# Attention and expert layer on one core: the score tiles' PSUM banks split two and four instead of three and three

## The chip, the cores and the metric

One Trainium2 chip, one of its cores. The metric is the device time of one execution of the program in microseconds (us); several runs are given, and their median is the time before. One further execution was recorded by the hardware profiler; all rows below come from it.

## What is computed

The input is x of 8 batches, 1024 tokens, width 256. The reference computes, in float32,

```python
x = x + layernorm(attention(layernorm(x)))     # 16 heads of width 16, softmax over 1024 keys
x = x + layernorm(experts(layernorm(x)))       # 16 routed experts, top 8, and one shared
```

The attention is the ordinary one: `scores = q @ k.T` for each head, a softmax over the keys, the weighted sum of v, and a projection. The change touches the attention stage alone.

## The kernel before

The program has two stages one after the other: the attention (`attention_stage`, all 8 batches) and the experts (`expert_stage`). The second starts when the first is done.

**Tiling of the attention.** Four heads make a quad. A batch has 8 steps: step s is quad s // 2 and the half s % 2 of the queries (512 of them). A step has 8 units, one for each chunk of 128 keys, so a batch has 64 units (u = 0 to 63), and the stage has 512. A unit has four score tiles of 128 keys by 512 queries, one for each head of the quad (line 302, called st here); ScalarE takes their exponentials into `probs` (line 511), and TensorE multiplies these with v into `o_bank`, eight matmul records (line 324, called PV here).

**The maxima.** The softmax needs the maximum of each query's scores over all keys before the exponentials. So TensorE computes the scores a second time, transposed, 128 queries by 512 keys (line 314, called sm here), and VectorE takes the maximum of each tile (line 578). This runs two steps ahead: the unit that works on step s also makes four sm tiles for step s + 2. The maxima are combined (line 585), transposed and written into a row of `q_stack`, so that the scores of line 302 come out with the maximum taken off.

**Row groups.** st and sm matmuls contract over 64 rows. Tiles with e = 0 use rows 0 to 63 of the array, tiles with e = 1 rows 64 to 127. Neighbours in the queue with different e run at the same time.

**The banks.** PSUM has eight banks and the stage uses all: `st_bank` three, `sm_bank` three, `o_bank`, `job_bank`. A ring is used in turn: tile n goes to bank n % 3. Before tile n is written, TensorE waits until ScalarE has read tile n - 3 (`exp_done`, line 300), and for the maxima until VectorE has (`smax_read`, line 312).

**The order of TensorE's queue** is written by hand in `batch` (lines 404 to 438). In unit U:

```python
scores(0)         # st tile 0 of unit U + 1
scores(1)
maximum(0, 0)     # sm tile, e = 0
pv(U, S, s, kc)   # waits for all four exponentials of unit U
maximum(0, 1)     # e = 1
scores(2)
maximum(1, 0)     # e = 0
scores(3)
job(kind, ...)    # if this unit has one
maximum(1, 1)     # e = 1
```

TensorE takes its queue strictly in this order. The score tiles of a unit are made one unit ahead of their PV: tiles 0 and 1 just before the PV of the unit before, tiles 2 and 3 just after it.

**Jobs.** The table `JOBS` (lines 40 to 54) gives most units one piece of other work in `job_bank`. In a full batch (1 to 6) there are 32 units with a large job: 16 halves of QK projections, 8 halves of V, 8 halves of OP (the output projection). 16 units have four transposes (OT 8, CT 4, XT 4), 8 a single small transpose (SH), and 8 have no job. Batch 0 has no CT and OP jobs, so 24 of its units are large; batch 7 has no XT, QK and V jobs, so 8 are large, and its last 16 units have no maxima either. ScalarE and VectorE read `job_bank` in the unit after (lines 515 to 518 and 668 to 671). In the first unit of a step ScalarE also copies `o_bank` to `o_sb` after its four exponentials (line 501), and that step's first PV waits for this.

**ScalarE's queue** in a unit: its four exponentials in order, each waiting for its st tile, then the copy `o_sb` in the first unit of a step, then the reading of the job. **VectorE's queue**: the reading of the job, two maxima, statistics of a layernorm in some units, two maxima.

Of the kernel before, what the change touches and what calls it, by code (L numbers as in the profile page):

```python
# [8 lines left out]
CH = 128  # L9
CHUNKS = SEQ // CH  # L10
HALF = SEQ // 2
HC = HALF // CH
# [1 line left out]
QUADS = HEADS // 4  # L14
STEPS = 2 * QUADS
UNITS = STEPS * CHUNKS
RING = 3
VW = DH + 1
EXPERTS, HID, TOPK = 16, 128, 8
ALL_E = EXPERTS + 1  # L20
# [43 lines left out]
def skipped(job, first, last):  # L64
    kind, off, i, part = job
    return off == -1 and first or off == 1 and last or last and kind == "SH" and i == STEPS
# [9 lines left out]
def attention_stage(nc, x, x1, wq, wk, wv, wo, biases, ob, ident_dram):  # L76
# [4 lines left out]
    with ctx:  # L81
        def sb(name, shape, dt=F32):
            return ctx.enter_context(nc.sbuf_tensor(name, shape, dt))

        def pb(name, shape):
            return ctx.enter_context(nc.psum_tensor(name, shape, F32))

        def sem(name):
            return ctx.enter_context(nc.semaphore(name))
# [17 lines left out]
        q_stack = [[qk_stack[q][:, p, 0, :] for p in range(2)] for q in range(QUADS)]  # L107
        k_stack = [[qk_stack[q][:, p, 1, :] for p in range(2)] for q in range(QUADS)]
# [3 lines left out]
        probs = [sb(f"probs{i}", [128, 4, HALF]) for i in range(2)]  # L112
        score_max = [sb(f"score_max{f}", [128, 4 * HC, 2]) for f in range(2)]
# [20 lines left out]
        w_raw = {n: probs[0][:, i, :].rearrange("p (k d) -> p k d", k=KD) for i, n in enumerate("qkvo")}  # L134


        st_bank = [pb(f"st_bank{i}", [128, HALF]) for i in range(RING)]
        sm_bank = [pb(f"sm_bank{i}", [128, HALF]) for i in range(RING)]
        o_bank = pb("o_bank", [128, HALF])
        job_bank = pb("job_bank", [128, 512])  # L140
        first_bank = [job_bank, o_bank]
# [24 lines left out]
        exp_done = sem("exp_done")  # L166
        pv_done = sem("pv_done")
        smax_ready = sem("smax_ready")
        smax_read = sem("smax_read")
# [120 lines left out]
        def _(pe):  # L290
            mm = nc.tensor.matmul
            before = []

            def st(U, s, kc, j, new_step):

                q, f, p, e, tile = s // 2, s % 2, j // 2, j % 2, 4 * U + j
                if new_step is not None:
                    pe.wait_ge(shift_loaded, 64 * (new_step + 1))
                if tile >= RING:
                    pe.wait_ge(exp_done, tile - RING + 1)  # L300
                rows = slice(64 * e, 64 * e + 64)
                mm(st_bank[tile % RING][:, :], k_stack[q][p][rows, kc * CH:(kc + 1) * CH],  # L302
                   q_stack[q][p][rows, f * HALF:(f + 1) * HALF], start=True, stop=True).then_inc(st_ready, 1)

            def smax(S, s, kc, half, e):

                q, f = s // 2, s % 2
                p, c = kc // HC, kc % HC
                tok = f * HALF + c * CH
                n = 32 * S + 4 * kc + 2 * half + e  # L310
                if n >= RING:
                    pe.wait_ge(smax_read, n - RING + 1)
                rows = slice(64 * e, 64 * e + 64)
                mm(sm_bank[n % RING][:, :], q_stack[q][p][rows, tok:tok + CH],  # L314
                   k_stack[q][p][rows, half * HALF:(half + 1) * HALF], start=True, stop=True).then_inc(smax_ready, 1)

            def pv(U, S, s, kc):

                q = s // 2
                if kc == 0 and not (isinstance(S, int) and S == 0):  # L320
                    pe.wait_ge(o_stored, S)
                pe.wait_ge(exp_done, 4 * U + 4)
                for j in range(4):
                    last = mm(o_bank[32 * j:32 * j + 32, :], v_quad[q][:, kc, VW * j:VW * j + 32],  # L324
                              probs[0 if kc % 2 == 0 else 1][:, j, :], start=(kc == 0), stop=(kc == CHUNKS - 1))
                last.then_inc(pv_done, 1)
# [66 lines left out]
            for S in range(2):  # L393
                for n in range(4 * CHUNKS):
                    smax(S, S, n // 4, n // 2 % 2, n % 2)
                if S == 0:
                    job("SH", 0, 0)
            for i in range(4):
                job("V", 0, i, job_bank=first_bank[(i + 1) % 2], banks=2)
            before.pop(0)  # L400
            for j in range(RING):
                st(0, 0, 0, j, 0)

            def batch(b, first, last):
                for u in range(UNITS):
                    s, kc = u // CHUNKS, u % CHUNKS
                    U, S = UNITS * b + u, STEPS * b + s
                    maxima = s + 2 < STEPS or not last
                    if kc == 0 and s % 2 == 0:
                        if maxima:  # L410
                            B2 = b if s < 6 else b + 1
                            pe.wait_ge(stack_loaded[(s // 2 + 1) % QUADS], STACK_INC * (B2 + 1))
                        pe.wait_ge(v_copied, QUADS * b + s // 2 + 1)

                    def maximum(half, e):
                        if maxima:
                            smax(S + 2, (s + 2) % STEPS, kc, half, e)

                    def scores(j):
                        if u + 1 < UNITS:  # L420
                            st(U + 1, (u + 1) // CHUNKS, (u + 1) % CHUNKS, j, S + 1 if kc == CHUNKS - 1 else None)
                        elif not last:
                            st(U + 1, 0, 0, j, S + 1)

                    if u == 0 and first:
                        st(U, s, kc, 3, None)
                    scores(0)
                    scores(1)
                    maximum(0, 0)
                    pv(U, S, s, kc)  # L430
                    maximum(0, 1)
                    scores(2)
                    maximum(1, 0)
                    scores(3)
                    if u in JOBS and not skipped(JOBS[u], first, last):
                        kind, off, i, part = JOBS[u]
                        job(kind, b + off, i, part)
                    maximum(1, 1)

            for b in range(BATCHES):  # L440
                batch(b, b == 0, b == BATCHES - 1)
# [12 lines left out]
        def _(act):  # L454
# [41 lines left out]
            def store_o(S):  # L496

                act.wait_ge(pv_done, CHUNKS * S)
                if not (isinstance(S, int) and S == 1):
                    act.wait_ge(job_ready["OT"], S - 1)  # L500
                nc.scalar.activation(o_sb[:, :], o_bank[:, :], ACT.Copy).then_inc(o_stored, 1)  # L501

            def batch(b, first, last):
                for u in range(UNITS):
                    s, kc = u // CHUNKS, u % CHUNKS
                    U, S = UNITS * b + u, STEPS * b + s
                    for j in range(4):
                        act.wait_ge(st_ready, 4 * U + j + 1)
                        if j == 0 and U >= 2:
                            act.wait_ge(pv_done, U - 1)  # L510
                        nc.scalar.activation(probs[kc % 2][:, j, :], st_bank[(4 * U + j) % RING][:, :],  # L511
                                             ACT.Exp).then_inc(exp_done, 1)
                    if kc == 0 and not (first and s == 0):
                        store_o(S)
                    if u - 1 in JOBS and not skipped(JOBS[u - 1], first, last):
                        kind, off, i, part = JOBS[u - 1]
                        if kind in ("XT", "QK", "V", "CT", "OP") and part != 0:
                            job(kind, b + off, i)

            for b in range(BATCHES):  # L520
                batch(b, b == 0, b == BATCHES - 1)
# [8 lines left out]
        def _(dve):  # L530
            v = nc.vector
# [39 lines left out]
            def reduce(S, s, kc, half):  # L571

                f = s % 2
                p, c = kc // HC, kc % HC
                for e in range(2):
                    n = 32 * S + 4 * kc + 2 * half + e
                    dve.wait_ge(smax_ready, n + 1)
                    v.reduce_max(score_max[f][:, HC * (2 * p + e) + c, half:half + 1], sm_bank[n % RING][:, :],  # L578
                                 AX_X).then_inc(smax_read, 1)

            def combine_maxima(S, f):
# [71 lines left out]
            for S in range(2):  # L653
                for kc in range(CHUNKS):
                    reduce(S, S, kc, 0)
                    reduce(S, S, kc, 1)
                if S == 0:
                    combine_maxima(0, 0)
                    job("SH", 0, 0)
# [742 lines left out]
```

## Time and profile before

| | |
|---|---|
| runs shown, us | 3030.65, 3031.05, 3024.32 (median 3030.65) |
| profiled execution's own time, us | 3024.05 |
| its span, first to last instruction, us | 3022.2 |
| TensorE matmul busy in the span | 2836.8 us (94%) |
| TensorE weight load busy | 1741.7 us (58%) |
| VectorE busy | 2276.0 us (75%) |
| ScalarE busy | 1611.8 us (53%) |
| GpSimd busy | 542.7 us (18%) |
| mean granted TensorE clock | 0.971 of full |

The busy shares are means over two unlike stages. TensorE's matmul records overlap and their ends are modelled, so 94% does not say that the array streams 94% of the time. A weight load (PEld) stands ahead of each matmul and carries its waits; the moments at which weight loads start are the sharpest marks of TensorE's progress.

### The profile page before, as it was taken

The page shows a single profiled execution, that of the slowest core. Times are in us where ns is not written, and L with a number is a line of the kernel's source. Part 1 is how long each engine was busy: PE and PEld are TensorE (multiplying, and loading weights), DVE is VectorE, ACT ScalarE, POOL GpSimd, SP SyncE. Part 2 cuts the span into 40 slices and gives each one's busy share as a digit, 9 for nine tenths or more (in the row PEclk, how much of TensorE's full clock was granted, in tenths as well). Part 3 has the DMA queues.
Part 4 walks back from the last instruction along what each step waited for, and adds up shares of the span by engine and source line. Part 5 has one row for each costly group of instructions (what it writes and reads, how often), then busy time and mean ns, then how long its engine had stood idle before and what let it go on. Part 6 is the DMA issues. An engine that isn't in the chain of part 4 may idle for free. (4 is left out here: it accounts for less than half of the span.)

```text
span 3022.2 us, 47722 instructions
## 1 busy us (share of the span) xinstructions
PE 2836.8 (94%) x17026; PEld 1741.7 (58%) x17026; DVE 2276.0 (75%) x4772; ACT 1611.8 (53%) x3079; POOL 542.7 (18%) x664
## 2 busy tenths in 40 slices
PE   5999999999999999999998389999999999999997
PEld 3433443344434433444332278888888888888886
DVE  5899999999999999899994265666665656665654
ACT  1577777777777777777777132223232322222222
POOL 4010310312203103131011311111111111111111
PEclk8899999999999999999999599999999999999999
DMA  5212343033322331333200143232322322222221
GB/s 94 38 26 40 44 78 50 30 57 44 61 40 57 50 50 33 54 44 65 44 22 15 57 132 78 75 78 74 76 69 66 74 78 78 77 75 74 78 67 53
DMA packets 120396, 180.59 MB, mean 60 GB/s; under 512 B 14160, under 2 KB 76768, under 8 KB 118112
## 3 DMA queue, kind: packets, MB, share of 16 engines
q1 hardware_dynamic: 120160, 177.55, 27.6%
q8 instruction: 136, 2.23, 0.3%
q14 instruction: 100, 0.82, 0.1%
HBM read 108.81 MB, written 17.30 MB: 42 GB/s over the span
## 5 line engine op out<-in xcount | busy, mean ns | idle before, releaser
L578 DVE TENSOR_REDUCE score_max<-sm_bank 128x1 f32<-128x512 f32 x2048 | 1306.2, 682 | 114.8 <-PE sm_bank L314 105.8
L511 ACT ACTIVATE probs<-st_bank 128x512 f32<-128x512 f32 x2048 | 1097.6, 599 | 347.3 <-PE st_bank L302 345.6
L314 PE MATMUL sm_bank<-qk_stack 64*128 64x512 f32 x2048 | 793.2, 462 | 21.6 <-DMA qk_stack<-qk_stack 10.5
L302 PE MATMUL st_bank<-qk_stack 64*128 64x512 f32 x2048 | 747.7, 449 | 21.9 <-ACT probs L511 21.0
L314 PEld LDWEIGHTS sm_bank<-qk_stack 64*128 64x128 f32 x2048 | 327.1, 187 | 575.0 <-DVE score_max L578 528.8
L1078 ACT ACTIVATE gate_act<-g_bank 128x512 f32<-128x512 f32 x272 | 162.4, 597 | 837.5 <-PE u_bank L990 837.5
L324 PE MATMUL o_bank<-probs,v_quad 128*32 128x512 f32 x4096 | 545.5, 605 | 8.6 <-ACT o_sb L501 7.3
L1244 DVE TENSOR_TENSOR gated<-gate_act,u_bank 128x512 f32<-128x512 f32 x256 | 176.0, 687 | 346.5 <-ACT gate_act L1078 346.1
L1004 PE MATMUL y_bank<-f_w_hi,h_hi 128*128 128x256 f32 x1088 | 316.8, 291 | 37.7 <-DVE h_lo L1255 37.7
L302 PEld LDWEIGHTS st_bank<-qk_stack 64*128 64x128 f32 x2048 | 307.9, 184 | 72.1 <-ACT probs L511 49.0
L1004 PE MATMUL y_bank<-f_w_hi,h_lo 128*128 128x256 f32 x1088 | 308.7, 284 | 0.0
L1004 PE MATMUL y_bank<-f_w_lo,h_hi 128*128 128x256 f32 x1088 | 307.7, 283 | 0.0
L1346 POOL TENSOR_SCALAR f_x_in<-f_x_in,f_mv,f_rstd 128x256 f32<-128x256 f32 x64 | 90.9, 1433 | 885.7 <-DVE f_rstd L1160 885.7
L1004 PEld LDWEIGHTS y_bank<-f_w_hi,h_hi 128*128 128x128 f32 x1088 | 208.6, 192 | 60.6 <-DVE h_lo L1255 51.6
L1247 DVE TENSOR_TENSOR h<-gated,cb 128x512 f32<-128x512 f32 x256 | 179.1, 700 | 59.8 <-DMA cb<-comb_dram 51.6
L990 PE MATMUL g_bank<-f_xT_hi,f_w_hi 128*128 128x512 f32 x544 | 219.0, 403 | 1.5 <-DVE gated L1244 1.5
L990 PE MATMUL g_bank<-f_xT_lo,f_w_hi 128*128 128x512 f32 x544 | 218.2, 401 | 0.0
L990 PE MATMUL g_bank<-f_xT_hi,f_w_lo 128*128 128x512 f32 x544 | 217.6, 400 | 0.0
L990 PE MATMUL u_bank<-f_xT_hi,f_w_hi 128*128 128x512 f32 x544 | 215.9, 397 | 0.0
L990 PE MATMUL u_bank<-f_xT_lo,f_w_hi 128*128 128x512 f32 x544 | 215.4, 396 | 0.0
L990 PE MATMUL u_bank<-f_xT_hi,f_w_lo 128*128 128x512 f32 x544 | 215.0, 395 | 0.0
L1004 PEld LDWEIGHTS y_bank<-f_w_hi,h_lo 128*128 128x128 f32 x1088 | 208.8, 192 | 8.4
(184 smaller groups left out, 3558.3 us busy)
## 6 DMA issues: line engine op xcount, KB each, us to landing
cb<-comb_dram SPq DMA_DIRECT2D x256, 256.0 KB, 3.9
qk_stack<-qk_parts SPq DMA_DIRECT2D x384, 128.0 KB
x_in<-in_x SPq DMA_DIRECT2D x8, 1024.0 KB, 6.2
x_res<-in_x SPq DMA_DIRECT2D x16, 512.0 KB, 3.8
x<-x_res SPq DMA_DIRECT2D x16, 512.0 KB, 2.9
f_x_in<-x SPq DMA_DIRECT2D x16, 512.0 KB, 4.0
f_x_res<-x SPq DMA_DIRECT2D x16, 512.0 KB, 7.2
out<-f_x_res SPq DMA_DIRECT2D x16, 512.0 KB, 4.9
```

Source lines behind the costliest of these rows:

```text
L302: mm(st_bank[tile % RING][:, :], k_stack[q][p][rows, kc * CH:(kc + 1) * CH], q_stack[q][p][rows, f * HALF:(f + 1) * HALF], start=True, sto ...
L314: mm(sm_bank[n % RING][:, :], q_stack[q][p][rows, tok:tok + CH], k_stack[q][p][rows, half * HALF:(half + 1) * HALF], start=True, stop=True ...
L324: last = mm(o_bank[32 * j:32 * j + 32, :], v_quad[q][:, kc, VW * j:VW * j + 32], probs[0 if kc % 2 == 0 else 1][:, j, :], start=(kc == 0), ...
L511: nc.scalar.activation(probs[kc % 2][:, j, :], st_bank[(4 * U + j) % RING][:, :], ACT.Exp).then_inc(exp_done, 1)
L578: v.reduce_max(score_max[f][:, HC * (2 * p + e) + c, half:half + 1], sm_bank[n % RING][:, :], AX_X).then_inc(smax_read, 1)
L990: last = mm(bank[:, :], w[b][:, e, col + k * HID:col + (k + 1) * HID], xT[par][a][:, k, :], start=(t == 0), stop=(t == len(steps) - 1))
L1004: last = mm(y_bank[:, c, :], h[i][a][:, c * CH:(c + 1) * CH], w[b][:, e, 2 * D:3 * D], start=(e == 0 and t == 0 and c % 2 == 0), stop=(e = ...
L1078: a_(gate_act[i][:, :], g_bank[i][:, :], ACT.Silu).then_inc(S["silu_done"], 1)
L1244: v.tensor_tensor(gated[:, :], gate_act[i][:, :], u_bank[i][:, :], ALU.mult).then_inc(S["gated_done"], 1)
L1247: v.tensor_tensor(h32[i][:, :], gated[:, :], cb[e % 4][:, :], ALU.mult).then_inc(S["h_done"], 1)
L1346: gp.tensor_scalar(x_in[:, c, :], x_in[:, c, :], mv[:, c, 0:1], rstd[:, c:c + 1], ALU.subtract, ALU.mult).then_inc(S["f_x_normed"], 1)
```

## The change

`RING = 3` becomes `ST_RING, SM_RING = 2, 4`: two banks for the tiles of the exponentials, four for those of the maxima, eight in all as before. Each wait looks back by the new number. Ahead of the first unit only two st tiles can be made, so tile 2 moves into the first unit. Nothing else is added, removed or reordered.

```diff
-RING = 3
+ST_RING, SM_RING = 2, 4
...
-        st_bank = [pb(f"st_bank{i}", [128, HALF]) for i in range(RING)]
-        sm_bank = [pb(f"sm_bank{i}", [128, HALF]) for i in range(RING)]
+        st_bank = [pb(f"st_bank{i}", [128, HALF]) for i in range(ST_RING)]
+        sm_bank = [pb(f"sm_bank{i}", [128, HALF]) for i in range(SM_RING)]
...
-                if tile >= RING:
-                    pe.wait_ge(exp_done, tile - RING + 1)
+                if tile >= ST_RING:
+                    pe.wait_ge(exp_done, tile - ST_RING + 1)
...
-                mm(st_bank[tile % RING][:, :], k_stack[q][p][rows, kc * CH:(kc + 1) * CH],
+                mm(st_bank[tile % ST_RING][:, :], k_stack[q][p][rows, kc * CH:(kc + 1) * CH],
...
-                if n >= RING:
-                    pe.wait_ge(smax_read, n - RING + 1)
+                if n >= SM_RING:
+                    pe.wait_ge(smax_read, n - SM_RING + 1)
...
-                mm(sm_bank[n % RING][:, :], q_stack[q][p][rows, tok:tok + CH],
+                mm(sm_bank[n % SM_RING][:, :], q_stack[q][p][rows, tok:tok + CH],
...
-            for j in range(RING):
+            for j in range(ST_RING):
                 st(0, 0, 0, j, 0)
...
                     if u == 0 and first:
+                        st(U, s, kc, 2, None)
                         st(U, s, kc, 3, None)
...
-                        nc.scalar.activation(probs[kc % 2][:, j, :], st_bank[(4 * U + j) % RING][:, :],
+                        nc.scalar.activation(probs[kc % 2][:, j, :], st_bank[(4 * U + j) % ST_RING][:, :],
...
-                    v.reduce_max(score_max[f][:, HC * (2 * p + e) + c, half:half + 1], sm_bank[n % RING][:, :],
+                    v.reduce_max(score_max[f][:, HC * (2 * p + e) + c, half:half + 1], sm_bank[n % SM_RING][:, :],
```

## Rows read from the trace of the kernel before

**Rows 1.** The page, the span in 40 slices: granted TensorE clock in tenths

```profile
PEclk8899999999999999999999599999999999999999
```

**Rows 2.** Waits over the whole span: us in total, times, longest

```profile
PEld sm_bank L314 <- DVE score_max L578: 528.8, 834, 1.1
...
PEld st_bank L302 <- ACT probs L511: 49.0, 111, 0.9
...
PE sm_bank L314 <- DVE score_max L578: 9.5, 30, 0.6
```

**Rows 3.** Timeline, start and length in us: a unit with a large job

```profile
849.69 0.16 PEld L324 LDWEIGHTS o_bank<-probs,v_quad 128*32 128x32 f32 x8 [0.37 <-issue]
...
851.25 1.09 ACT L511 ACTIVATE probs<-st_bank 128x512 f32<-128x512 f32 x2 [0.57 <-PE st_bank L302]
...
852.24 0.50 PE L314 MATMUL sm_bank<-qk_stack 64*128 64x512 f32 x1
852.24 0.29 PEld L302 LDWEIGHTS st_bank<-qk_stack 64*128 64x128 f32 x2
...
852.35 0.19 PEld L314 LDWEIGHTS sm_bank<-qk_stack 64*128 64x128 f32 x1
852.58 0.39 PE L314 MATMUL sm_bank<-qk_stack 64*128 64x512 f32 x1
...
852.90 0.16 PEld L324 LDWEIGHTS o_bank<-probs,v_quad 128*32 128x32 f32 x8 [0.37 <-issue]
```

**Rows 4.** Timeline: a unit with the single small transpose (SH)

```profile
840.85 0.16 PEld L324 LDWEIGHTS o_bank<-probs,v_quad 128*32 128x32 f32 x8 [0.37 <-issue]
...
841.85 0.29 PEld L302 LDWEIGHTS st_bank<-qk_stack 64*128 64x128 f32 x2
...
842.42 2.06 ACT L511 ACTIVATE probs<-st_bank 128x512 f32<-128x512 f32 x4 [0.55 <-PE st_bank L302]
...
842.72 0.18 PEld L302 LDWEIGHTS st_bank<-qk_stack 64*128 64x128 f32 x1
...
843.07 0.18 PEld L302 LDWEIGHTS st_bank<-qk_stack 64*128 64x128 f32 x1 [0.16 <-ACT probs L511]
843.13 0.18 PEld L314 LDWEIGHTS sm_bank<-qk_stack 64*128 64x128 f32 x1
...
843.56 0.16 PEld L324 LDWEIGHTS o_bank<-probs,v_quad 128*32 128x32 f32 x8 [0.25 <-ACT probs L511]
```

**Rows 5.** Timeline: the unit after it, with four transposes (OT)

```profile
845.81 0.29 PEld L302 LDWEIGHTS st_bank<-qk_stack 64*128 64x128 f32 x2
...
846.47 0.16 PEld L324 LDWEIGHTS o_bank<-probs,v_quad 128*32 128x32 f32 x8 [0.37 <-ACT probs L511]
```

**Rows 6.** Timeline: a unit (u = 1) that ends on a wait for VectorE

```profile
692.46 0.16 PEld L324 LDWEIGHTS o_bank<-probs,v_quad 128*32 128x32 f32 x8 [0.37 <-ACT probs L511]
...
695.27 0.18 PEld L314 LDWEIGHTS sm_bank<-qk_stack 64*128 64x128 f32 x1 [0.30 <-DVE score_max L578]
...
695.69 0.16 PEld L324 LDWEIGHTS o_bank<-probs,v_quad 128*32 128x32 f32 x8 [0.24 <-issue]
```

**Rows 7.** Timeline: last unit of a step (u = 23), before the copy `o_sb`

```profile
760.12 0.16 PEld L324 LDWEIGHTS o_bank<-probs,v_quad 128*32 128x32 f32 x8 [0.25 <-ACT probs L511]
...
763.32 0.16 PEld L324 LDWEIGHTS o_bank<-probs,v_quad 128*32 128x32 f32 x8 [0.65 <-ACT o_sb L501]
```

**Rows 8.** Timeline of weight loads: first PV of batches 0, 1 and 7, last PV

```profile
103.26 0.15 PEld L324 LDWEIGHTS o_bank<-probs,v_quad 128*32 128x32 f32 x7 [0.36 <-ACT probs L511]
...
294.95 0.15 PEld L324 LDWEIGHTS o_bank<-probs,v_quad 128*32 128x32 f32 x7 [0.73 <-ACT o_sb L501]
...
1478.65 0.16 PEld L324 LDWEIGHTS o_bank<-probs,v_quad 128*32 128x32 f32 x8 [0.73 <-ACT o_sb L501]
...
1659.54 0.16 PEld L324 LDWEIGHTS o_bank<-probs,v_quad 128*32 128x32 f32 x8 [1.49 <-ACT probs L511]
```

**Rows 9.** Busy us of PE, PEld, DVE, ACT, POOL near the stage's end; clock, DMA, GB/s

```profile
1615.00:1660.00 45.00, 37.12 (x212) 11.61 (x212) 5.82 (x13) 34.83 (x68) 0.00 (x0) 1.00 0.04 12
```

## The prediction, made before the changed kernel was run

> **What bounds the kernel now.** I read the page first, then the waits, then the timeline of single units.
>
> The page shows a granted TensorE clock at full (2.4 GHz) for the whole attention stage after its first slices [rows 1]. So the stage can be read with one set of durations.
>
> The waits over the span name VectorE as the great releaser: the weight load of `sm_bank` (line 314) waited 528.8 us for the maxima of line 578, ten times the 49.0 us that the weight load of `st_bank` (line 302) waited for the exponentials [rows 2]. Read alone, that asks for more `sm` banks. But the matmul row of the same tile waited for VectorE only 9.5 us [rows 2]. Most of the 528.8 us stands behind a PV, where the weight loader is idle because the array is still streaming PV; the label is only the last semaphore of the next load. So I go by whole units, from the first weight load of one PV to that of the next.
>
> *A unit with a large job* takes 852.90 - 849.69 = 3.21 us, and nothing of the last group waits: its PV follows with the releaser "issue" [rows 3]. TensorE is the bound there. *A unit with the small transpose* takes 843.56 - 840.85 = 2.71 us, and its PV starts when the fourth exponential is done: ScalarE's four start at 842.42 and take 2.06 us together, so about 0.49 us apart, and the second of them (st tile 3) ends near 842.42 + 0.49 + 0.60 = 843.51 [rows 4]. The chain is PV, 1.00 us later the loads of st 2 and 3 (841.85), 0.57 later their exponentials, then the next PV. It is the same in a unit without a job. *A unit with four transposes* takes 846.47 - 843.56 = 2.91 us [rows 5]. A few units end on VectorE: in u = 1 the last sm load came only at 695.27, and the unit took 3.23 us [rows 6]. The last unit of a step waits for the copy `o_sb` and takes 3.20 us unless its job is large [rows 7].
>
> **The change, part by part.**
>
> *Four banks for the maxima.* The wait of sm tile n now looks at the maximum of tile n - 4, one tile (about 0.6 us) further back. That removes the wait at the end of u = 1, which is 3.23 - 2.71 = 0.52 us long at most, and those like it. It can gain only where another chain does not end last.
>
> *Two banks for the exponentials.* st tile 0 of unit U + 1 now waits for the exponential of tile 2 of unit U instead of tile 1, and tile 1 waits for that of tile 3 instead of tile 2. The exponential of tile 3 is the very thing that frees the PV of unit U, and st tile 1 of unit U + 1 stands *ahead* of this PV in TensorE's strict queue. Today, in the small unit, tile 0 loads at 842.72 and tile 1 at 843.07, when the exponential of tile 2 lets it [rows 4]. With two banks tile 0 takes the slot of 843.07 (2.22 us after the PV) and tile 1 cannot load before 843.56 (2.71 after the PV), the moment at which PV itself starts today. Behind tile 1 come one sm tile at the same moment, on the other rows, and then the PV. From such a lone load to the next PV the rows have 843.56 - 843.13 = 0.43 us in the one unit and 695.69 - 695.27 = 0.42 us in the other, where no exponential was late [rows 4, 6]. So the chain gives a floor for every unit:
>
> 2.71 + 0.43 = **3.14 us**.
>
> *Large jobs.* 3.21 is above 3.14, so the floor does not bind. What could still push: today the second st load stands at 852.24 + 0.29 - 0.18 = 852.35, which is 2.66 after the PV; it must now wait until 2.71, 0.05 us. But that load is made early: the matmul that belongs to the load at 852.35 starts at 852.58, and is 0.39 us long where the one with a bare load is 0.50, so 0.11 us of a load shows when it isn't made early; 0.23 - 0.11 = 0.12 us of room against 0.05 [rows 3]. Cost zero; if the room were not there, 0.05 us each. Tiles 2 and 3 now wait for the exponentials of tiles 0 and 1: those run 851.25 to 852.34 for the pair after a PV at 849.69, and the next pair ends well before 1.1 us after the PV even behind a job's reading, so I take nothing.
>
> *Small jobs, no job, four transposes.* All go to 3.14. Those that VectorE held above that come down to it; the ones held by `o_sb` stay at 3.20.
>
> *The sum,* by batches. Batches 1 to 6 take (1478.65 - 294.95) / 6 = 197.28 us each [rows 8]. Less 32 large units at 3.21 (102.72) and two at 3.20 (6.40), 30 light units share 88.16, so 2.94 each. At 3.14 they take 94.20: +6.04, times six +36.2. Batch 0 takes 191.69: less 24 x 3.21 and four at 3.20 leaves 101.85 for 36 light units; at 3.14 it is 113.04: +11.2. Batch 7, to its last PV, takes 180.89 for 63 units: less 8 x 3.21 and five at 3.20 leaves 139.21 for 50; at 3.14 it is 157.0: +17.8. Its last units have no maxima, but the same chain of exponentials. Together **+65.2 us** for 266 light units.
>
> *The rest.* The 64 sm tiles ahead of the first unit run at the pace of VectorE, one maximum after the other, with three banks or four: nothing. The moved st tile 2 of the very first unit: below 1 us, once. The expert stage starts later and is otherwise the same: its banks are not touched. SP's loads and GpSimd's copies wait for counts of st and PV and move along with them.
>
> Against the profiled execution that is 3024.05 + 65.2 = 3089.3 us. The median of the runs shown is 6.6 us above that execution, while one of the runs is beside it; the same sum from the median is 3095.9. I take the middle, 3092.
>
> A rule speaks against my sign. Rows 2 show one gap, in front of `sm_bank`, over and over. The Trainium skill, Perfetto Trace Analysis, Optimization Strategy, says that the same gap repeating on an engine that should be saturated can mean too few PSUM buffers for the next tile; by it the bank should go where this change puts it, and the time should fall. Here the trace agrees only for units like u = 1. The sum by that rule is the first rival's.
>
> **The rivals.**
>
> *Faster.* The st waits fall inside time that is lost anyway, and the four sm banks take out VectorE's. Then each light unit comes down to what holds it without VectorE: in a full batch 15 units with transposes at 2.91 and 15 with a small job or none at 2.71, 84.3 instead of 88.2, so -3.9; about the same in the first and last batch, some -28 us: 2996. For it: the 528.8 us, and u = 1. Against it: the load of st tile 1 already waits for ScalarE with three banks [rows 4]. It decides if the exponential of tile 3 ended before the slot of tile 1, 2.36 us after the PV in the unit of four transposes (845.81 + 0.11 - 843.56) [rows 5]; it ends at 2.66. Chance 0.04.
>
> *No change.* The extra wait is there but smaller than 0.43 us, because PV can start as soon as st tile 1 is loaded, and the gain above pays the rest. With a net cost below 0.03 us for a light unit it is within 9 us: 3024 to 3040. Chance 0.04.
>
> *Slower still.* The large units have no room for the late load, and each of the 32 x 6 + 24 + 8 = 224 takes 0.05 us more: +11, 3103. Chance 0.06.
>
> *The clock.* Light units leave TensorE idle longer. If the clock fell to its lower level (1.2 GHz), the 1.00 us from PV to the next load would double: in one light unit in ten, +27 us, 3119. Against it: the last 45 us of the units, where TensorE is busy for 37.1 us only, still have a clock of 1.00 [rows 9]. The Trainium skill, TensorE: Matmul & The Clock Gate, What's actually happening, says that the throttled state is the default and activity releases it; rows 9 show that activity thinner than in full batches is enough. Chance 0.02.
>
> **How the numbers follow.** The forecast, 3.14 us for light units, has a chance of 0.84. Its own unknowns are the lone load to PV (if the 0.11 us of a bare load were hidden there as it is in a large unit, 266 x 0.11 = 29 us less, 3063) and which of the two levels of time the median shows (6.6 us). The range is 3070 to 3108: below, most of the way to the cheaper load; above, the late load in the large units. Left out are the faster and unchanged cases, the clock and part of the tails. A measurement of this kernel can tell about 0.3% (9 us) from no change. Faster by more than that 0.04, within it 0.04, slower 0.92.
>
> **What would show it.** In the changed profile: a small unit's timeline with st tile 0 loading about 2.2 us and st tile 1 about 2.7 us after the PV, the second released by the exponentials, and the next PV 0.43 later; light units all at 3.14 and hardly any shorter; large units still 3.21; waits of st loads and matmuls for ScalarE many times today's; u = 1 no longer waiting for VectorE; the last PV at about 1725 instead of 1659.54, and the expert stage as long as before. It is wrong if light units stay below 3.0, if large units grow, or if the clock in the attention stage drops below full.

## The result, and the profile after

The changed kernel takes 3092.1 us (median of 8 runs, 3088.8 to 3099.8) against 3026.5 us for the kernel before (8 runs, 3023.0 to 3031.1): a ratio of 1.0221, 95% interval 1.0208 to 1.0234. It is slower by some 66 us. The forecast was 3092, range 3070 to 3108.

The profiled execution of the changed kernel took 3098.2 us, with a span of 3096.4 us. Read it like the one before: waits, single units, then the marks of the batches. In its line numbers VectorE's maxima are L579 and the exponentials L512.

The waits over the whole span (us in total, times, longest) answer to [rows 2]:

```profile
PEld sm_bank L314 <- DVE score_max L579: 491.6, 762, 1.1
...
PEld st_bank L302 <- ACT probs L512: 146.2, 405, 1.0
...
PE st_bank L302 <- ACT probs L512: 35.8, 106, 0.8
```

The weight loads of `st_bank` wait for the exponentials three times as long as before (146.2 us against 49.0), their matmul rows 35.8 us against 21.0: more, but not the "many times" that the prediction named. The big label fell only from 528.8 to 491.6 us although its bank count grew: 415 us of it stand directly behind PVs, 0.84 us each time, where the array is streaming (416 us before).

The timeline (start and length in us) of the unit with the small transpose, the same place as [rows 4]:

```profile
872.46 0.16 PEld L324 LDWEIGHTS o_bank<-probs,v_quad 128*32 128x32 f32 x8 [0.33 <-issue]
...
874.03 1.78 ACT L512 ACTIVATE probs<-st_bank 128x512 f32<-128x512 f32 x3 [0.55 <-PE st_bank L302]
...
874.68 0.18 PEld L302 LDWEIGHTS st_bank<-qk_stack 64*128 64x128 f32 x1 [0.16 <-ACT probs L512]
...
875.16 0.18 PEld L302 LDWEIGHTS st_bank<-qk_stack 64*128 64x128 f32 x1 [0.31 <-ACT probs L512]
875.17 0.18 PEld L314 LDWEIGHTS sm_bank<-qk_stack 64*128 64x128 f32 x1
...
875.59 0.16 PEld L324 LDWEIGHTS o_bank<-probs,v_quad 128*32 128x32 f32 x8 [0.24 <-issue]
```

After the PV at 872.46 st tile 0 loads 2.22 us later and tile 1 2.70 us later, both released by ScalarE; the next PV follows the pair of loads after 0.42 to 0.43 us and ends its wait on "issue": its own exponential was done at 874.03 + 1.08 = 875.11. The unit takes 3.13 us instead of 2.71. The unit with four transposes behind it ends at 878.73, so 3.14 us instead of 2.91. The large unit after that:

```profile
878.73 0.16 PEld L324 LDWEIGHTS o_bank<-probs,v_quad 128*32 128x32 f32 x8 [0.25 <-issue]
...
881.29 0.32 PEld L302 LDWEIGHTS st_bank<-qk_stack 64*128 64x128 f32 x2
...
881.63 0.39 PE L314 MATMUL sm_bank<-qk_stack 64*128 64x512 f32 x1
...
881.95 0.16 PEld L324 LDWEIGHTS o_bank<-probs,v_quad 128*32 128x32 f32 x8 [0.34 <-issue]
```

It takes 3.22 us, against 3.21 [rows 3]. Tile 1 loads at 881.29 + 0.32 - 0.18 = 881.43, that is 2.70 after the PV, 0.04 later than before, and the early matmul of 0.39 us is still there.

The marks of the batches answer to [rows 8]:

```profile
104.61 0.20 PEld L324 LDWEIGHTS o_bank<-probs,v_quad 128*32 128x32 f32 x8 [0.44 <-ACT probs L512]
...
309.00 0.16 PEld L324 LDWEIGHTS o_bank<-probs,v_quad 128*32 128x32 f32 x8 [0.30 <-ACT o_sb L502]
...
1531.63 0.16 PEld L324 LDWEIGHTS o_bank<-probs,v_quad 128*32 128x32 f32 x8 [0.30 <-ACT o_sb L502]
...
1729.61 0.16 PEld L324 LDWEIGHTS o_bank<-probs,v_quad 128*32 128x32 f32 x8 [1.49 <-ACT probs L512]
```

| us | before | after | more | forecast |
|---|---|---|---|---|
| batch 0 | 191.69 | 204.39 | 12.7 | 11.2 |
| batches 1 to 6, together | 1183.70 | 1222.63 | 38.9 | 36.2 |
| batch 7, to its last PV | 180.89 | 197.98 | 17.1 | 17.8 |
| first to last PV | 1556.3 | 1625.0 | 68.7 | 65.2 |
| last PV to the end | 1362.7 | 1366.8 | 4.1 | 0 |

### The profile page after: what moved, and what is told of

It reads as the page before. It is cut to its first block and busy times, and to the rows that moved or that the text cites. A ratio compares the mean times of both kernels' runs of the same rounds, so it can differ in the third digit from the quotient of the medians.

```text
span 3096.4 us, 47722 instructions
## 1 busy us (share of the span) xinstructions
PE 2913.4 (94%) x17026; PEld 1773.1 (57%) x17026; DVE 2286.1 (74%) x4772; ACT 1626.8 (53%) x3079; POOL 540.3 (17%) x664
## 5 line engine op out<-in xcount | busy, mean ns | idle before, releaser
L579 DVE TENSOR_REDUCE score_max<-sm_bank 128x1 f32<-128x512 f32 x2048 | 1316.0, 683 | 169.3 <-PE sm_bank L314 164.3
L512 ACT ACTIVATE probs<-st_bank 128x512 f32<-128x512 f32 x2048 | 1112.4, 597 | 401.8 <-PE st_bank L302 388.4
L302 PE MATMUL st_bank<-qk_stack 64*128 64x512 f32 x2048 | 807.9, 459 | 37.7 <-ACT probs L512 35.8
L314 PE MATMUL sm_bank<-qk_stack 64*128 64x512 f32 x2048 | 804.6, 464 | 11.7 <-DMA qk_stack<-qk_stack 11.1
L314 PEld LDWEIGHTS sm_bank<-qk_stack 64*128 64x128 f32 x2048 | 339.9, 187 | 533.9 <-DVE score_max L579 491.6
L302 PEld LDWEIGHTS st_bank<-qk_stack 64*128 64x128 f32 x2048 | 331.3, 184 | 187.0 <-ACT probs L512 146.2
```

The source lines that it names most:

```text
L302: mm(st_bank[tile % ST_RING][:, :], k_stack[q][p][rows, kc * CH:(kc + 1) * CH], q_stack[q][p][rows, f * HALF:(f + 1) * HALF], start=True, ...
L314: mm(sm_bank[n % SM_RING][:, :], q_stack[q][p][rows, tok:tok + CH], k_stack[q][p][rows, half * HALF:(half + 1) * HALF], start=True, stop=T ...
```

## The experiments

Each edit starts from the kernel named. The runs of a group share the runs of the kernel before; ratios are to those.

### The wait alone, with the banks left as they were

```diff
-                if tile >= RING:
-                    pe.wait_ge(exp_done, tile - RING + 1)
+                back = 2 if j == 1 and tile > 3 else RING
+                if tile >= back:
+                    pe.wait_ge(exp_done, tile - back + 1)
```

> The kernel before with its three and three banks; only st tile 1 of each unit (from the second unit on) waits as if there were two banks, for the exponential of tile 3 of the unit before. Theory (this one wait, ahead of PV in TensorE's queue, is the whole cost): light units go to 3.13 to 3.14 us, large ones stay at 3.21 to 3.23, and the time is that of the changed kernel within 5 us, 3087 to 3097, ratio to before 1.020 to 1.024. Rival (the place or the sharing of the PSUM banks costs it): the time stays that of the kernel before, 3026.

Measured: 3093.2 us, ratio 1.0223 (1.0203 to 1.0242). From first to last PV 1625.1 us, the changed kernel's 1625.0. The small unit of its timeline:

```profile
873.37 0.16 PEld L325 LDWEIGHTS o_bank<-probs,v_quad 128*32 128x32 f32 x8 [0.34 <-issue]
...
875.24 0.18 PEld L303 LDWEIGHTS st_bank<-qk_stack 64*128 64x128 f32 x1
876.07 0.18 PEld L303 LDWEIGHTS st_bank<-qk_stack 64*128 64x128 f32 x1 [0.65 <-ACT probs L512]
...
876.50 0.16 PEld L325 LDWEIGHTS o_bank<-probs,v_quad 128*32 128x32 f32 x8 [0.24 <-ACT probs L512]
```

Tile 0 loads early as in the kernel before (1.87 us after the PV), tile 1 late at 2.70, and the unit takes 3.13 us. So neither the place of the banks nor their number as such costs anything that shows: one wait, once in each unit, does.

### The other three waits, and then only two of them

```diff
+                back = 2 if j != 1 and tile > 3 else RING     # first run
+                back = 2 if j > 1 and tile > 3 else RING      # second run
```

> The kernel before with three and three banks; st tiles 0, 2 and 3 wait as if there were two banks, tile 1 does not. Theory: tile 0 comes to the slot of tile 1, 2.22 us after the PV, and the PV of a small unit is freed at 2.71 all the same; tiles 2 and 3 find the exponentials of tiles 0 and 1 long done. So 3026 to 3033, ratio 1.000 to 1.002. Rival (any tightening of the ring costs, in proportion to how many waits it tightens): at least half of the 65 us, above 3058.

Measured: 3038.3 us, ratio 1.0046 (1.0033 to 1.0060). A miss, 5 us above the expected range, and the theory was too simple. The small unit:

```profile
848.04 0.16 PEld L325 LDWEIGHTS o_bank<-probs,v_quad 128*32 128x32 f32 x8 [0.37 <-issue]
...
850.25 0.19 PEld L303 LDWEIGHTS st_bank<-qk_stack 64*128 64x128 f32 x2 [0.16 <-ACT probs L512]
850.36 0.19 PEld L315 LDWEIGHTS sm_bank<-qk_stack 64*128 64x128 f32 x1
...
850.91 0.14 PEld L325 LDWEIGHTS o_bank<-probs,v_quad 128*32 128x32 f32 x6 [0.36 <-ACT probs L512]
```

Tiles 0 and 1 load together at 2.21 us. But the sm tile behind them is on the same 64 rows as tile 0 and comes one matmul later, so the way from the load to the PV is 0.66 us, not 0.43: 2.87 us instead of 2.71.

> The kernel before with three and three banks; only st tiles 2 and 3 wait as if there were two banks. The run that tightened tiles 0, 2 and 3 came out 14 us slower; its trace has small units at 2.87 us instead of 2.71, with tile 0 loaded at 2.21 and an sm tile on the same 64 rows behind it, 0.66 us to the PV. Theory: tile 0 is the whole of those 14 us, so now 3024 to 3029, ratio 0.999 to 1.001. Rival (tiles 2 and 3 cost it behind a job's reading): 3035 or more.

Measured: 3026.7 us, ratio 1.0003 (0.9989 to 1.0016). Tile 0 is what the other run paid for. Tiles 2 and 3 do cost something in one unit of a batch, u = 24, where ScalarE has both the copy `o_sb` and a job to read ahead of its exponentials:

```profile
764.87 0.16 PEld L325 LDWEIGHTS o_bank<-probs,v_quad 128*32 128x32 f32 x8 [0.65 <-ACT o_sb L502]
...
766.34 0.18 PEld L303 LDWEIGHTS st_bank<-qk_stack 64*128 64x128 f32 x1 [0.17 <-ACT probs L512]
...
768.02 0.16 PEld L325 LDWEIGHTS o_bank<-probs,v_quad 128*32 128x32 f32 x8 [0.37 <-issue]
```

Tile 3 loads 1.47 us after the PV instead of about 1.1, and the unit takes 3.15 us instead of 2.91. In the changed kernel the floor of 3.13 hides all but 0.02 of that.

### What the fourth bank of the maxima is worth

```diff
-ST_RING, SM_RING = 2, 4
+ST_RING, SM_RING = 2, 3
```

> Two banks for the exponentials, three for the maxima, one bank unused. Theory: the floor of 3.13 us is the same, and the lengthened units leave VectorE time to catch up, so the fourth bank of the maxima is worth next to nothing: 3091 to 3096, ratio 1.021 to 1.023. Rival (the fourth bank gives back some 28 us of VectorE's waits and so hides a larger loss): about 3120, ratio 1.031.

Measured: 3096.0 us, ratio 1.0234 (1.0216 to 1.0252); first to last PV 1623.7 us, 1.3 us *less* than with four. The bank bought nothing. Longer units leave VectorE time to catch up: u = 1 and u = 11, which had ended on its waits at 3.23 and 3.48 us, take 3.13 with three banks as well.

### Fewer banks for the maxima

```diff
-ST_RING, SM_RING = 2, 4
+ST_RING, SM_RING = 3, 2     # first run
+ST_RING, SM_RING = 4, 2     # second run, 3 or 4 tiles made ahead as fits
```

> Three banks for the exponentials, two for the maxima, one bank unused. Theory (what stands ahead in the strict queue decides): the third sm tile of a unit waits for the maximum of the first, which VectorE takes only 1.2 us after the PV, or 1.8 us when it reads a job first; st tile 3 is queued behind it. About half of the units lose 0.3 to 0.7 us: 3120 to 3230. Rival (VectorE has slack on average and two banks are a double buffer, which is enough): below 3050.

> The split the other way round: four banks for the exponentials, two for the maxima. Theory: the waits of the maxima's tiles cost what they cost with three and two banks, and the fourth bank of the exponentials frees a tile that is not late, so within 5 us of that kernel, 3120 to 3230. Rival (the change was the wrong way round, and ScalarE needed the bank): faster than before, below 3020.

Measured: 3239.1 us, ratio 1.0704 (1.0677 to 1.0732), and 3232.9 us, ratio 1.0695 (1.0679 to 1.0711). Both are a little above the range, and 6 us apart where 5 was said; the waits are nearly the same in both. The stretch ahead of the first unit, whose 64 sm tiles go through the same two banks, is a part that the range had left out: the first PV comes at 115.74 and 114.57 us instead of 103.26. Two lines of the waits of the first:

```profile
PEld sm_bank L314 <- DVE score_max L578: 785.3, 1351, 1.3
...
PE sm_bank L314 <- DVE score_max L578: 89.2, 275, 0.8
```

The matmul rows of `sm_bank` waited 9.5 us before [rows 2]; here it is 89.2. Half the units were expected to lose; in the trace even units without a job take 3.30 us instead of 2.73, so nearly all of them lose. Only the last units of batch 7, which have no maxima, stay at 2.67 us. A unit of the first run, from its PV to the third sm tile, with st tile 3 behind it:

```profile
791.07 0.16 PEld L324 LDWEIGHTS o_bank<-probs,v_quad 128*32 128x32 f32 x8 [0.24 <-ACT probs L511]
...
792.54 0.18 PEld L314 LDWEIGHTS sm_bank<-qk_stack 64*128 64x128 f32 x1 [0.28 <-DVE score_max L578]
792.54 0.18 PEld L302 LDWEIGHTS st_bank<-qk_stack 64*128 64x128 f32 x1
```

The pair loads 1.47 us after the PV and waits for VectorE, as the theory had it; in a unit of the kernel before it is 1.11 us. The maxima need their third bank. That a fourth bank for the exponentials is worth anything beside two of theirs is not shown: the two ratios lie 0.0009 apart, well inside their intervals.

### The length of an exponential

The changed kernel with shorter exponentials for tiles 2 and 3:

```diff
+                        cols = 384 if j > 1 and U > 1 else 512
-                        nc.scalar.activation(probs[kc % 2][:, j, :], st_bank[(4 * U + j) % ST_RING][:, :],
+                        nc.scalar.activation(probs[kc % 2][:, j, 0:cols], st_bank[(4 * U + j) % ST_RING][:, 0:cols],
```

> The changed kernel, but from the third unit on the exponentials of st tiles 2 and 3 take 384 of the 512 queries; the last 128 columns of these tiles are left out. Theory (the fourth exponential sets the floor): each of the two is about 0.1 us shorter, so light units fall from 3.134 to about 2.93 us, those with transposes no lower than 2.91; large units stay at 3.21 to 3.23; some 50 us less in all, 3035 to 3050. Rival (the banks' place or TensorE's own work sets it, ScalarE is busy only 53%): no change, 3092.

Measured: 3033.8 us, ratio 1.0031 (1.0013 to 1.0049), 1 us below the range.

```profile
845.20 0.16 PEld L324 LDWEIGHTS o_bank<-probs,v_quad 128*32 128x32 f32 x8 [0.37 <-issue]
...
846.76 0.87 ACT L513 ACTIVATE probs<-st_bank 128x384 f32<-128x384 f32 x2 [0.54 <-PE st_bank L302]
...
847.68 0.18 PEld L302 LDWEIGHTS st_bank<-qk_stack 64*128 64x128 f32 x1 [0.20 <-ACT probs L513]
...
848.11 0.16 PEld L324 LDWEIGHTS o_bank<-probs,v_quad 128*32 128x32 f32 x8 [0.24 <-issue]
```

The two exponentials end at 847.63, so 0.87 us after the first began, where two full ones take 1.08 to 1.09. Tile 1 loads 2.48 us after the PV instead of 2.70, and the unit takes 2.91 us. ScalarE is busy only half of the span, and yet what its last two exponentials save comes off the light units (those with transposes are back at the 2.91 to 2.92 us of the kernel before, where TensorE's own work binds). The kernel leaves out a quarter of these two tiles, so it does not compute the same thing; it only prices the wait.

### The tile behind the PV

```diff
                     scores(0)
-                    scores(1)
                     maximum(0, 0)
                     pv(U, S, s, kc)
+                    scores(1)
```

> The changed kernel with st tile 1 queued behind the PV instead of ahead of it. Theory: the PV is freed at once, but with two banks tile 3 then waits for the exponential of a tile 1 that is made only after the PV: load 1.00, exponential to 2.16, load of tile 3 at 2.21, its exponential to 3.37, PV at 3.43 us. Every unit, large ones too, takes about 3.43 us, which is 0.2 to 0.3 above the changed kernel: 3200 to 3230. Rival (it is only the place ahead of the PV that costs, not the two banks): light units fall back below 3.0 and the time to about 3030.

Measured: 3468.8 us, ratio 1.1475 (1.1450 to 1.1500). Much slower, as the theory had it, but far outside its range: small units came to 3.47 us, near the 3.43 expected, large ones to 4.17. One of these, in the timeline:

```profile
1051.48 0.16 PEld L324 LDWEIGHTS o_bank<-probs,v_quad 128*32 128x32 f32 x8 [0.36 <-issue]
...
1053.66 0.18 PEld L302 LDWEIGHTS st_bank<-qk_stack 64*128 64x128 f32 x1 [0.88 <-ACT probs L512]
...
1054.08 0.19 PEld L348 LDWEIGHTS job_bank<-xT_hi,wq_hi 128*128 128x128 f32 x1 [0.24 <-issue]
...
1055.65 0.16 PEld L324 LDWEIGHTS o_bank<-probs,v_quad 128*32 128x32 f32 x8 [0.37 <-issue]
```

Tile 3 waits until 2.18 us after the PV, and I had left out what is queued behind it: the job starts at 2.60, takes 0.9, and the last group 0.67. So the next run put the job ahead of the waiting tile:

```diff
-                    scores(3)
                     if u in JOBS and not skipped(JOBS[u], first, last):
                         kind, off, i, part = JOBS[u]
                         job(kind, b + off, i, part)
+                    scores(3)
```

> The kernel with two and four banks and st tile 1 behind the PV, which took 3469 us where 3200 to 3230 were expected; its large units took 4.15 to 4.17 us, with st tile 3 loading at 2.18 and the job only after it. Now the job stands ahead of st tile 3. Theory (what is queued behind a waiting load pays for it in full): large units 3.77 us (job to 2.55, exponential of tile 3 to 3.71), light ones 3.43 to 3.50, in all 3290 to 3320. Rival (the missing overlap of the row groups costs it): no less than 3430.

Measured: 3341.1 us, ratio 1.1032 (1.1001 to 1.1062). That one exchange gave back 128 us, and the ordinary units are close to what was expected: large ones 3.74 us, light ones 3.36 to 3.43. The total is 21 us above the range, and two things had been left out. The large units at the end of a step take 4.23 to 4.36 us, since the copy `o_sb` comes behind a now late exponential; and TensorE's clock fell near the end (the last section). How much the clock cost the median is open: the profiled execution took 3354.65 us, 14 us more than the median.

### Two waits on one load

In the changed kernel's trace 27 light units take 3.22 us, not 3.13: the one at position 6 of each step, where st tiles 0 and 1 open the next step and wait for the row of maxima as well. In u = 62:

```profile
915.46 1.08 ACT L512 ACTIVATE probs<-st_bank 128x512 f32<-128x512 f32 x2 [0.86 <-PE st_bank L302]
...
916.66 0.18 PEld L302 LDWEIGHTS st_bank<-qk_stack 64*128 64x128 f32 x1 [0.30 <-issue]
...
917.12 0.16 PEld L324 LDWEIGHTS o_bank<-probs,v_quad 128*32 128x32 f32 x8 [0.25 <-issue]
```

The exponential ends at 916.54 and the load comes 0.12 us later, not 0.05, and to the PV it is 0.46 us, not 0.43. The edit:

```diff
-                if new_step is not None:
+                if new_step is not None and tile < 4:
                     pe.wait_ge(shift_loaded, 64 * (new_step + 1))
...
+                    if kc == CHUNKS - 2 and not (last and s == STEPS - 1):
+                        pe.wait_ge(shift_loaded, 64 * (S + 2))
                     maximum(1, 1)
```

> The changed kernel; the wait for the row of maxima is taken from the st tiles of a step's first unit and stands once, ahead of the last sm tile of the unit two before. In the changed kernel's trace the units at position 6 of a step without a large job take 3.226 us instead of 3.134, and the st load there follows the exponential after 0.114 us with a separate wait instruction between, instead of 0.051. Theory (two waits on one load are taken one after the other, and the second shows only now that the exponential comes last): these 27 or so units fall to 3.13, in all about 2.5 us less, 3086 to 3092. Rival (the lateness comes from VectorE or from the landing of the row): they stay at 3.22.

Measured: from first to last PV 1622.4 us, 2.6 less than the changed kernel, and u = 62 takes 3.13 us:

```profile
914.25 0.18 PEld L302 LDWEIGHTS st_bank<-qk_stack 64*128 64x128 f32 x1 [0.30 <-ACT probs L514]
...
914.68 0.16 PEld L324 LDWEIGHTS o_bank<-probs,v_quad 128*32 128x32 f32 x8 [0.24 <-issue]
```

The whole kernel did not show it: 3098.2 us, ratio 1.0250 (1.0233 to 1.0267), above the expected 3086 to 3092. The profiled execution, 3094.36 us, is the fastest of the four; it places the gain in the units and does not say where the others lost it. That stays open.

### A try for something faster

If the kernel before loses time only where VectorE is overloaded in light units, statistics could move to units with spare time, with three and three banks:

```diff
-X_STATS = {0: 0, 2: 1, 5: 2, 6: 3, 7: 4, 8: 5, 9: 6, 10: 7}
-A_STATS = {14: (0, 0), 15: (0, 1), 17: (0, 2), 20: (0, 3), ...}
-SEEDS = {16: "x", 21: "a0", 40: "a1"}
+X_STATS = {2: 0, 5: 1, 6: 2, 7: 3, 8: 4, 9: 5, 15: 6, 16: 7}
+A_STATS = {17: (0, 0), 20: (0, 1), 21: (0, 2), 23: (0, 3), ...}
+SEEDS = {17: "x", 25: "a0", 40: "a1"}
```

> Three and three banks; some of VectorE's layernorm statistics move from light units (positions 0, 10, 14 of a batch) to large ones (15, 16, 21) and to 23, and two seeds of the square root by one and four units. Theory (VectorE's waits in the kernel before come from light units in which it has over 3.1 us of work, while it has 0.7 us to spare in the large ones): units 1 and 11 fall from 3.23 and 3.48 to 3.1 or less, in all 4 to 12 us less, ratio 0.996 to 0.999. Rival (the waits only move on): ratio 1.000.

Measured: 3026.7 us, ratio 1.0002 (0.9990 to 1.0015). Units 1 and 11 did fall, to 2.90 and 3.09 us, but u = 18 rose from 2.96 to 3.45:

```profile
745.16 0.16 PEld L324 LDWEIGHTS o_bank<-probs,v_quad 128*32 128x32 f32 x8 [0.25 <-ACT probs L511]
...
746.74 0.18 PEld L314 LDWEIGHTS sm_bank<-qk_stack 64*128 64x128 f32 x1 [0.40 <-DVE score_max L578]
...
747.17 0.42 PEld L365 LDWEIGHTS job_bank<-ident,o_sb 128*128 128x128 f32 x4 [0.25 <-DVE shift_row L616]
```

Units 15 to 17 now carried more of VectorE's work and u = 18 met the backlog; units 24 to 28 rose by 0.05 to 0.14 us as well. The rival was right: the wait moved.

### The changed kernel once more

> The changed kernel once more, beside the others of this call. Theory: ratio 1.020 to 1.024; in the profile the first PV to the last one 1625 us within 1, and the rest, ahead of and behind the units, differs by up to 6 us from run to run, as it does between the profiles so far (1358.9 to 1367.2 us from the last PV to the end). Rival (the rest grew because of the change): from the last PV to the end 1366 or more here too, and 1363 or less in all kernels with the old waits of this call.

Measured: 3092.8 us, ratio 1.0220 (1.0199 to 1.0242); first to last PV 1625.1 us; from there to the end 1364.7 us. The other profiles of the group have 1362.1, 1371.7 and 1356.1 us there, with and without two and four banks. The theory's ratio and its 1625 us held. The other half is not settled: in this group both kernels with two and four banks are above both with three and three (1356.1 and 1362.1), as the rival had it, but this one stays below the rival's 1366. Over all profiles the two kinds overlap: the kernel with the waits of tiles 0, 2 and 3, on three and three banks, has 1366.7 us, the one with short exponentials, on two and four, 1358.9. So the 4.1 us of the table above lies within what profiles differ by, and whether any of it belongs to the change is not shown.

## Why the prediction was right, and where its steps missed

*What bounds the kernel.* Right where it mattered. The label with the most waiting (528.8 us) was not what the change could win back: beside two banks for the exponentials a fourth bought nothing in time, and the waits of units like u = 1 went away with three as well, once the units were longer. (What a fourth would bring beside three for the exponentials has no run: PSUM has no ninth bank.) The units that end on VectorE are six of the 30 light ones of a full batch (u = 1, 3, 4, 11, 13 and 19, at 3.05 to 3.48 us), and some others stand above 2.71 or 2.91 by 0.05 to 0.25 us. The sum did not suffer, since it went by whole batches.

*The chain and its floor.* Right, and shown from three sides: the wait of tile 1 alone gives the whole loss; the other waits, without it, cost 14 us and not 66; and shortening the exponentials by 0.21 us takes 0.22 us off the small unit. The term 2.71 + 0.43 = 3.14 measured 3.13, and 3.10 in the units of batch 7 without maxima (2.67 in the last), where I took 3.14 too.

*Large jobs at zero.* Right: 3.22 instead of 3.21 us in the unit shown, and 0.7 us over all 224 of them. The load came 0.04 late, and the room of 0.12 held.

*A wait that I took at one size for all.* Missed: the 27 light units at position 6 take 3.22 us, 0.09 above the floor, some 2.4 us in all. The step costed a light unit's wait as one wait; there the load carries two.

*Tiles 2 and 3 at nothing.* Missed for u = 24, which takes 3.15 us: 0.02 above the floor, small only because the floor hides the rest.

*The moved tile of the very first unit, "below 1 us".* No cost of it shows, though the unit went from 105.96 - 103.26 = 2.70 us to 108.91 - 104.61 = 4.30. The granted clock was below full there. The stretch from 103 to 106 us, in the changed kernel and in the one where only tiles 2 and 3 wait (the last three numbers are clock, DMA share and GB/s):

```profile
103.00:106.00 3.00, 2.60 (x11) 0.67 (x11) 0.69 (x1) 2.03 (x4) 0.89 (x2) 0.65 0.00 0
```

```profile
103.00:106.00 3.00, 2.95 (x14) 1.02 (x14) 0.84 (x2) 1.21 (x4) 0.67 (x2) 0.54 0.00 0
```

The second kernel makes three tiles ahead, as the kernel before, and its first unit took 3.86 us; with the moved statistics it took 3.85. To 4.30 that leaves 0.44 us, the 0.43 that the sum had counted for every light unit. And the kernel with the wait of tile 1 alone, which moves no tile, took 4.31 us. So some 1.2 of the 1.6 us are the clock's. Why the clock was full there in the profile of the kernel before is open.

*The total.* +65.2 forecast, +68.7 between the first and the last PV, +66 between the medians. Of the 3.5 us between the first two, the light units at position 6 are 2.4, the first unit 1.2 (its 1.6 less the 0.43 in the sum); the last units of batch 7 give back half a microsecond. That 3092 met the median of 3092.1 to 0.1 us is luck: it was the middle between two starting points 6.6 us apart.

*The rivals.* "Faster" rested on the repeated gap in front of `sm_bank`, and on what the Trainium skill, Perfetto Trace Analysis, Optimization Strategy, says of such gaps. The rule points at buffers, and with fewer banks the maxima do pay: 3239 us. But the same gap says nothing of what a fourth bank would bring: 3092.1 us with it, 3096.0 us without, in different groups of runs, and the units 1.3 us shorter without. "Slower still" by late loads in large units did not come. A mark named for being wrong, a clock below full in the attention stage, did occur, but only around the first unit, and there in kernels with three and three banks too. After it the clock stayed full: the changed kernel's last 49 us of units, against [rows 9] (length; busy PE, PEld, DVE, ACT, POOL; clock; DMA share; GB/s):

```profile
1680.00:1729.00 49.00, 39.80 (x204) 12.23 (x204) 4.79 (x11) 34.84 (x66) 0.00 (x0) 1.00 0.04 11
```

Two other kernels did lose the clock there (the last section). The rival was also priced too low: a unit at the lower level took 4.82 us instead of 3.36, so 1.46 us more and not the 1.00 of the PV alone.

## What to carry to other kernels

In an engine that takes its queue in order, ask of each wait two things: what does it wait for, and what stands behind it. Here the wait for the last exponential was placed one tile ahead of the work that the same exponential frees, which put up to 0.43 us into every light unit; large units, bound by TensorE itself, paid almost nothing, so the loss is a maximum taken unit by unit, not a share of a busy time. A long total beside one label is no measure of what another buffer brings: tighten one wait at a time, on the old buffers, and the trace tells which one counts.

## What the runs showed of the hardware

*The clock can fall in a kernel whose TensorE is never idle for a microsecond.* In both kernels with tile 1 behind the PV most of the last units, those without maxima, took 4.82 us each at a granted clock of 0.50 (the 1.2 GHz level). In the one with the job behind tile 3, eight such units had first run at full clock, most at 3.36 us. Its units with maxima, these eight, and the rest:

```profile
2000.00:2035.00 35.00, 29.34 (x164) 10.52 (x156) 26.95 (x51) 22.68 (x42) 9.55 (x17) 1.00 0.05 16
2035.00:2063.00 28.00, 20.48 (x105) 6.32 (x109) 1.13 (x4) 18.45 (x35) 0.00 (x0) 1.00 0.06 19
2063.00:2097.00 34.00, 27.90 (x87) 7.67 (x83) 0.68 (x2) 14.79 (x28) 0.00 (x0) 0.50 0.00 0
```

In the one with the job ahead of tile 3 the clock fell about 1 us into the first of these units, so what went before are light units with maxima, of 3.36 to 3.91 us (the 0.93 is a short fall of its own near 1852 us):

```profile
1850.00:1900.00 50.00, 44.52 (x234) 16.24 (x232) 37.86 (x73) 30.84 (x58) 9.56 (x17) 0.93 0.03 12
1900.00:1930.00 30.00, 25.24 (x98) 7.87 (x98) 7.90 (x15) 15.38 (x29) 0.00 (x0) 0.67 0.06 18
1930.00:1960.00 30.00, 24.15 (x75) 6.97 (x76) 0.00 (x0) 14.09 (x27) 0.00 (x0) 0.50 0.00 1
```

The longest idle time between matmul records is 0.78 us in the first kernel's last 62 us and 0.77 in the changed kernel's last 49, where the same units took 3.10 us and kept the clock. So rows 9 alone, a clock of 1.00 over a stretch of thin work, had not excluded the prediction's clock rival. What decides is not shown: ahead of its fall the second kernel's TensorE was busier (44.52 of 50 us) than the changed kernel's at its end (39.80 of 49). About 15 units by 1.4 to 1.5 us, some 20 us, are the clock's part in the profiled execution of the second kernel.

*Two waits in front of one load cost a unit about 0.09 us, once the later of them is what ends the wait.* In the kernel before, 0.03 us of it showed (2.74 us at position 6 against 2.71). Moved to another place of the queue, the cost left the units at position 6 (3.22 to 3.13 us).
